# Latent attention: the causal mask is added by VectorE, divisors are inverted ahead of the maxima, and values are projected in other turns

## What was changed

The product with the mask on TensorE, which closed each unit's scores, is gone. VectorE adds the mask to the diagonal block of each head, in place in the PSUM bank, for both twins, and then takes both maxima. On VectorE the reciprocals of the turn before come first in a turn; they stood behind the maxima. The moments of the next sequence move from turn 0 to turn 1, the scaling from turn 1 to 2, its transpose (xnT) from turn 1 to 2 and its latent product (latT) from turn 2 to 3. The four value projections move from turns 0 and 3 (two each) to turns 1 and 2 (one each, first half of the heads) and turn 0 of the next step (two, second half). GpSimd's small roots stand behind its products.

```diff
-    projected_at = {0: ["v0.0", "v1.0"], 3: ["v0.1", "v1.1"]}
+    projected_at, late_projected_at = {1: ["v0.0"], 2: ["v1.0"]}, {0: ["v0.1", "v1.1"]}
     factors_at = {0: "k1", 3: "k3"}
-    front_at = {1: ["xnT"], 2: ["latT"], 3: ["q0"], 4: ["k0", "q1", "k1"], 5: ["q2", "k2", "q3", "k3"]}
-    front_jobs = [job for i in sorted(front_at) for job in front_at[i]]
+    early_at = {3: ["latT"]}
+    front_at = {2: ["xnT"], 3: ["q0"], 4: ["k0", "q1", "k1"], 5: ["q2", "k2", "q3", "k3"]}
+    MOMENTS, SCALE = 1, 2
+    front_jobs = [job for at in (early_at, front_at) for jobs in at.values() for job in jobs]
+    late_jobs = [*late_values_at.values()] + [job for jobs in late_projected_at.values() for job in jobs]
...
     for i in range(turns):
         act_order += ["s" + name for name in twins(i)]
         act_order += [at[i] for at in (values_at, late_values_at) if i in at]
-        act_order += projected_at.get(i, []) + front_at.get(i, [])
+        for at in (early_at, projected_at, late_projected_at, front_at):
+            act_order += at.get(i, [])
...
         to_act = Ring(act_banks, sem("act_filled"), sem("act_drained"), act_order, front_jobs,
-                      late_values_at.values())
+                      late_jobs)
         to_dve = Ring(dve_banks, sem("dve_filled"), sem("dve_drained"), dve_order, [],
                       ["pT" + name for name in late_units] + ["out"])
+        masked = Count(sem("masked"), units)
         maxed = Count(sem("maxed"), units)
         turned = units[-2 * DIVIDE:] + units[:-2 * DIVIDE]
         inverted = Count(sem("inverted"), turned, [], units[-2 * DIVIDE:])
...
                 def step(front, back, done):
                     for i in range(turns):
-                        if front and i == 0 and not front.first:
-                            norm.rsqrt(pool, "", front)
-                        if done and i == OUT + 1 and not done.last:
-                            norm.rsqrt(pool, "y", done)
                         j, seq = lagging(i, DIVIDE, turns, back, done)
                         for name in twins(j) if seq else []:
...
                             nc.gpsimd.tensor_tensor(
                                 p, p, sums[:, at, 0:len(hs)].unsqueeze(2)
                                 .broadcast_to((P, len(hs), P * (t + 1))), ALU.mult).then_inc(divided.sem, 1)
+                        if front and i == MOMENTS and not front.first:
+                            norm.rsqrt(pool, "", front)
+                        if done and i == OUT and not done.last:
+                            norm.rsqrt(pool, "y", done)
...
             def _(dve):
+                def masked_(name, back):
+                    t, hs = unit(name)
+                    to_act.wait_filled(dve, "s" + name, back)
+                    last = to_act.bank("s" + name, back)[:, :].rearrange("p (h j) -> p h j", h=len(hs))[:, :, P * t:]
+                    nc.vector.tensor_tensor(last, last, c["mask_rows"][:, 0:len(hs), :], ALU.add)\
+                        .then_inc(masked.sem, 1)
+
+                def maximum(name, back):
+                    hs = unit(name)[1]
+                    dve.wait_ge(masked.sem, masked.done(name, back))
+                    nc.vector.tensor_reduce(
+                        neg_max[:, units.index(name), 0:len(hs)],
+                        to_act.bank("s" + name, back)[:, :].rearrange("p (h j) -> p h j", h=len(hs)),
+                        AX.X, ALU.max, negate=True).then_inc(maxed.sem, 1)
+
                 def step(front, back, done):
                     for i in range(turns):
-                        if front and i == 1 and not front.first:
-                            norm.pre_scaled(dve, front, x, to_act)
-                        for name in twins(i) if back else []:
-
-                            t, hs = unit(name)
-                            to_act.wait_filled(dve, "s" + name, back)
-                            nc.vector.tensor_reduce(
-                                neg_max[:, units.index(name), 0:len(hs)],
-                                to_act.bank("s" + name, back)[:, :].rearrange("p (h j) -> p h j", h=len(hs)),
-                                AX.X, ALU.max, negate=True).then_inc(maxed.sem, 1)
                         j, seq = lagging(i, DIVIDE, turns, back, done)
                         for name in twins(j) if seq else []:
                             at, heads = units.index(name), len(unit(name)[1])
                             to_act.wait_drained(dve, "s" + name, seq)
                             nc.vector.reciprocal(sums[:, at, 0:heads], sums[:, at, 0:heads])\
                                 .then_inc(inverted.sem, 1)
-                        if front and i == 0 and not front.first:
+                        if front and i == MOMENTS and not front.first:
                             if front.second:
                                 leaving_stage.wait_over(dve)
                             norm.pre_moments(dve, front, x)
+                        if front and i == SCALE and not front.first:
+                            norm.pre_scaled(dve, front, x, to_act)
+                        for name in twins(i) if back else []:
+                            masked_(name, back)
+                        for name in twins(i) if back else []:
+                            maximum(name, back)
                         j, seq = lagging(i, LAG, turns, back, done)
                         for name in twins(j) if seq else []:
                             job = "pT" + name
@@ -1873,6 +1889,17 @@
                             bias=neg_max[:, at, s:s + 1], accum_out=sums[:, at, s:s + 1])
                     ins.then_inc(to_act.drained.sem, 1)
 
...
-                        for job in projected_at.get(i, []) if back else []:
-                            t, half = int(job[1]), int(job[3])
-                            to_act.wait_filled(act, job, back)
-                            nc.scalar.copy(v[:, t, 8 * half:8 * half + 8, :],
-                                           to_act.bank(job, back)[:, :].rearrange("p (h d) -> p h d", h=8))\
-                                .then_inc(to_act.drained.sem, 1)
+                        for job in early_at.get(i, []) if front else []:
+                            factor_taken(job, front)
+                        for at, seq in ((projected_at, back), (late_projected_at, done)):
+                            for job in at.get(i, []) if seq else []:
+                                t, half = int(job[1]), int(job[3])
+                                to_act.wait_filled(act, job, seq)
+                                nc.scalar.copy(v[:, t, 8 * half:8 * half + 8, :],
+                                               to_act.bank(job, seq)[:, :].rearrange("p (h d) -> p h d", h=8))\
+                                    .then_inc(to_act.drained.sem, 1)
...
                     width = P * (t + 1)
                     for name in names:
                         to_act.wait_free(pe, "s" + name, back)
-                    for s in range(len(unit(names[0])[1])):
+                    heads = len(unit(names[0])[1])
+                    for s in range(heads):
                         for name in names:
                             h = unit(name)[1][s]
                             rows = slice(LD * (h % 2), LD * (h % 2) + LD)
-                            nc.tensor.matmul(to_act.bank("s" + name, back)[:, width * s:width * s + width],
+                            ins = nc.tensor.matmul(to_act.bank("s" + name, back)[:, width * s:width * s + width],
                                              qT[u][rows, h // 2, P * t:P * t + P],
-                                             kT[u][rows, h // 2, 0:width], start=s == 0, stop=False)
-                    for name in names:
-                        heads = len(unit(name)[1])
-                        last = to_act.bank("s" + name, back)[:, :].rearrange("p (h j) -> p h j", h=heads)
-                        nc.tensor.matmul(last[:, :, width - P:width], c["ident_bf"][:, :],
-                                         c["mask_rows"][:, 0:heads, :], start=False, stop=True)\
-                            .then_inc(to_act.filled.sem, 1)
+                                             kT[u][rows, h // 2, 0:width], start=s == 0, stop=s == heads - 1)
+                            if s == heads - 1:
+                                ins.then_inc(to_act.filled.sem, 1)
...
-                        for job in projected_at.get(i, []) if back else []:
-                            project_values(job, back)
+                        for job in early_at.get(i, []) if front else []:
+                            project(job, front)
+                        for at, seq in ((projected_at, back), (late_projected_at, done)):
+                            for job in at.get(i, []) if seq else []:
+                                project_values(job, seq)
                         if done and i == OUT:
                             to_dve.wait_free(pe, "out", done)
```

(27 more changed lines are left out.)

## What the kernel has to compute

```python
x = x + _layernorm(_L0_attn_ref(_layernorm(x), ...))
x = x + _layernorm(_L0_ffn_ref(_layernorm(x), ...))
x = x + _layernorm(_L1_attn_ref(_layernorm(x), w_kv_down, w_kv_up, w_q, w_out))
x = x + _layernorm(_L1_ffn_ref(_layernorm(x), ...))

def _L1_attn_ref(x, w_kv_down, w_kv_up, w_q, w_out):   # x: 32 sequences x 256 x 128
    kv = (x @ w_kv_down) @ w_kv_up                     # latent 128, then 2 * 1024
    k, v = kv[..., :1024], kv[..., 1024:]              # 16 heads of 64
    q = x @ w_q
    att = einsum('bqhd,bkhd->bhqk', q, k) * 64 ** -0.5
    att = where(causal, att, -inf)
    y = einsum('bhqk,bkhd->bqhd', softmax(att, -1), v)
    return y @ w_out
```

## Where the time went without the edit

| | |
|---|---|
| time, median of three (lowest to highest) | 3978.16 us (3973.5 to 3980.18) |
| the profiled execution | 3973.63 us, span 3971.5 us |
| busy over the span | PE 95%, PEld 74%, DVE 73%, ACT 67%, POOL 49% |
| 2700 to 3100 us, within the latent layer: busy | PE 391.52, PEld 301.93, DVE 233.48, ACT 251.54, POOL 155.46 of 400 us |
| the same stretch: granted clock | 1.00 |
| latent layer, first to last score product | 2334.1 to 3469.4 us |
| score products of one step's turns 0 to 5 begin at | 2615.52, 2619.74, 2624.71, 2629.06, 2637.72, 2644.23 us |
| the exponentials of the step's turns 0, 1 and 2 begin at | 2617.77, 2622.96, 2626.82 us |

### Profiler output for the unedited kernel

The page is one execution under the profiler, slowest core; times in us unless marked ns, Lnnn a source line. Parts: engine busy times, 40 slices in busy tenths (PEclk is TensorE's granted clock), DMA queues, the critical chain, the costliest instruction groups (busy, mean ns, idle before and its releaser), DMA issues. The chain is left out here.

```text
span 3971.5 us, 104003 instructions
## 1 busy us (share of the span) xinstructions
PE 3785.7 (95%) x34715; PEld 2920.3 (74%) x34969; DVE 2903.3 (73%) x7014; ACT 2675.5 (67%) x6409; POOL 1950.3 (49%) x1930
## 2 busy tenths in 40 slices
PE   7999999989999999999998999999999999999999
PEld 5777777757777765777776567777777777789998
DVE  6899999878888856888886855565556555656666
ACT  7999999858888843888886356666666666633333
POOL 4666666667777722677674433343334333411111
PEclk9999999989999999999999999999999999999999
DMA  3000000000000010000000100000000000000000
GB/s 107 1 0 0 0 0 0 1 19 24 20 20 24 20 29 20 17 13 13 16 13 19 31 26 1 0 0 0 0 0 0 0 0 0 0 6 9 9 9 9
DMA packets 69052, 47.64 MB, mean 12 GB/s; under 512 B 38361, under 2 KB 57953, under 8 KB 68833
## 3 DMA queue, kind: packets, MB, share of 16 engines
q1 hardware_dynamic: 68960, 46.43, 4.6%
HBM read 12.62 MB, written 4.19 MB: 4 GB/s over the span
## 5 line engine op out<-in xcount | busy, mean ns | idle before, releaser
L1870 ACT ACTIVATE l_probs<-l_act,l_neg_max 128x128 f32<-128x128 f32 (+1 forms) x1024 | 415.5, 425 | 273.9 <-DVE l_neg_max L1819 271.3
L1798 POOL TENSOR_TENSOR l_probs<-l_probs,l_sums 128x512 f32<-128x512 f32 x384 | 391.1, 1040 | 366.9 <-DVE l_sums L1827 366.9
L614 POOL TENSOR_TENSOR t_probs<-t_probs,t_neg_max 128x512 f32<-128x512 f32 x384 | 391.0, 1039 | 251.6 <-DVE t_neg_max L683 251.5
L1819 DVE TENSOR_REDUCE l_neg_max<-l_act 128x2 f32<-128x512 f32 (+1 forms) x384 | 247.0, 684 | 353.9 <-PE l_act L1982 161.1
L2196 ACT ACTIVATE e_hT<-e_act 128x512 f32<-128x512 f32 x256 | 152.7, 597 | 285.4 <-PE e_act L2217 285.4
L673 DVE SCALAR_TENSOR_TENSOR t_probs<-t_tanh_qk,scalars_sb,t_dve 128x512 f32<-128x512 f32 x384 | 269.9, 744 | 66.9 <-ACT t_tanh_qk L782 35.9
L1083 POOL TENSOR_TENSOR w_invQ<-w_lengthsQ,minus_half 128x16 f32<-128x16 f32 x64 | 243.9, 3811 | 87.3 <-DVE w_lengthsQ L1156 87.3
L1070 POOL TENSOR_TENSOR w_swappedQ<-w_rawQ,w_table 128x512 f32<-128x512 f32 x128 | 162.0, 1286 | 242.5 <-ACT w_rawQ L1268 242.5
L2229 PEld LDWEIGHTS e_dve<-e_sb,e_hT 128*128 128x128 f32 x2048 | 268.7, 191 | 16.1 <-ACT e_hT L2196 3.0
L2229 PE MATMUL e_dve<-e_sb,e_hT 128*128 128x128 f32 x2048 | 269.9, 275 | 2.5 <-ACT e_hT L2196 2.5
L2217 PE MATMUL e_act<-e_xnT,e_sb 128*128 128x256 f32 x1024 | 265.8, 382 | 0.0
(11 more groups left out here) (257 smaller groups left out, 10325.4 us busy)
## 6 DMA issues: line engine op xcount, KB each, us to landing
w_v_mid<-w_v SPq DMA_DIRECT2D x128, 130.0 KB, 2.3
z<-w_z_copy SPq DMA_DIRECT2D x32, 128.0 KB, 2.0
h<-z SPq DMA_DIRECT2D x32, 128.0 KB
out<-x_sb SPq DMA_DIRECT2D x32, 128.0 KB, 1.8
h<-z SPq DMA_DIRECT2D x32, 127.0 KB
wqkv_sb<-L_ffn_wqkv SPq DMA_DIRECT2D x2, 768.0 KB, 6.9
kv_up_sb<-L_attn_w_kv_up SPq DMA_DIRECT2D x1, 1024.0 KB, 9.7
e_sb<-L_ffn_w SPq DMA_DIRECT2D x1, 1024.0 KB, 5.6
```

The lines of the kernel that those rows point to most:

```text
L614: nc.gpsimd.tensor_tensor(p, p, neg_max[:, j, 0:len(gs)].unsqueeze(2) .broadcast_to((P, len(gs), P * (t + 1))), ALU.add).then_inc(shifted. ...
L1798: nc.gpsimd.tensor_tensor(p, p, sums[:, at, 0:len(hs)].unsqueeze(2) .broadcast_to((P, len(hs), P * (t + 1))), ALU.mult).then_inc(divided.s ...
L1819: nc.vector.tensor_reduce(neg_max[:, units.index(name), 0:len(hs)], to_act.bank("s" + name, back)[:, :].rearrange("p (h j) -> p h j", h=le ...
L1870: ins = nc.scalar.activation(probs[:, at % SLOTS, s * width:(s + 1) * width], bank[:, s * width:(s + 1) * width], ACT.Exp, bias=neg_max[:, ...
```

## Forecast, written ahead of the run

TensorE was taken to set the latent layer's pace. Each step would gain 2.5 us and lose about 4.0 us, some 47 us over 31 steps, giving 4025 us, range 3962 to 4066.

## Timing with the edit

The kernel now needs 0.91% more time.

The kernel took 4014.40 us (median of six runs, 4012.24 to 4020.20), the kernel before 3979.17 us in the same comparison; the ratio is 1.0091, 95% interval 1.0081 to 1.0102: slower by about 35 us. The profiled execution took 4012.24 us, span 4010.5 us.

A forecast was written before the change was run, and what follows sets the result against it.

The forecast's parts named there:

- TensorE sets the pace: Latent layer: TensorE is busy for 391.52 of 400 us, and a step takes 36.08 us.
- the removed mask product is worth 1.7 us of a step: Latent layer: mask costs TensorE about 0.4 us in each of two four-head turns, 0.2 us in each of four others.
- Two full adds cost about 1.3 us: VectorE, turns 0 and 3: one add with two inputs takes 744 ns; two, overlapped, about 1.3 us.
- the exponentials come a good 1 us later: Turns 0 and 3: maxima and exponentials come a good 1 us later because of the two full adds on VectorE.
- Inverting first ends the wait for GpSimd in turn 1: Turn 1: early reciprocals should end TensorE's wait for GpSimd, gaining about 0.8 us a step.
- Turn 1's products wait for the value copies of turn 0: Copies end near 7.1 us after turn 0's start; TensorE needs them near 5.8 us: 1.4 us lost.
- The bank for turn 3's scores comes 0.8 us late: VectorE's serial chain in turns 1 and 2, ahead of masks and maxima, frees this bank about 0.8 us late.
- The output product waits 1.8 us for its bank: Turn 3: bank emptied about 4.6 us after the scores begin, TensorE there after 2.8 us: 1.8 us lost.
- The sum: Latent layer: a step gains 2.5 and loses about 4.0 us; over 31 steps some 47 us, 4025 us in all.

## Looking back

### Why the prediction was right, and where a term was off

The main cause: the two adds per turn on VectorE (1.30 us together for four-head units, 0.75 us for two-head units) stand between scores and maxima, in a serial chain scores, adds, maxima, exponentials, reciprocals, adds, copies that TensorE waits for. In turns 0 to 3 this chain had been about as long as TensorE's work (the longest wait in its list was 0.4 us); now it is longer. From turn 0's scores to the output product of turn 3 it takes 19.10 us; with the mask put back on TensorE and all else as changed 17.54 us, and that kernel took 3976.48 us, level with before; with the mask left out altogether 16.58 us, and 3935.23 us in all. The adds cost 2.54 us of a step, the mask on TensorE 1.32 us: the difference, 1.22 us in 31 steps, is 38 us, and 35 us were measured. The adds' whole price falls in the first half of a step: from the output product of turn 3 to the next turn 0 it takes 18.16 us with the adds and without any mask. And 2.40 of the 2.54 us are the adds of the two turns of four heads, 1.20 us each; in the order of the kernel after those of turns 1 and 2 delay TensorE by only 0.13 us.

Contention with GpSimd is not part of the adds' price: two full adds took 1.30 us in turn 0, with GpSimd idle, and 1.30 us in turn 3, during its product. By the Trainium skill, "SBUF — State Buffer", section "SBUF: two separate sides", VectorE and GpSimd shut each other out only where the VectorE operation is in a two-port mode or has two SBUF inputs; the add has one of its inputs in PSUM, and the trace agrees, with 1.30 us both times.

Point by point:

- TensorE sets the pace, so the removed mask product is worth 1.7 us of a step. Right in kind, a little large: turns 0, 4 and 5 lost 0.39, 0.17 and 0.17 us; with two turns of the first kind and four of the second that is 1.46 us.
- Two full adds cost about 1.3 us, and the exponentials come a good 1 us later. Right for the adds, 1.30 us; the exponentials of turn 0 come 0.86 us later, since the mask product in front of them is gone.
- Inverting first ends the wait for GpSimd in turn 1. Right: in the trace after there is none. But it came with the new wait for the value copy at the same place and gained nothing on balance: with the mask on TensorE all the other changes together came out level with the old order (36.05 and 36.08 us a step), and with the reciprocals put behind the maxima again the ordinary step stayed at 37.25 us.
- Turn 1's products wait for the value copies of turn 0, 1.4 us. Right: 1.23 us between products, 1.44 us for the weight load.
- The bank for turn 3's scores comes 0.8 us late. This term was mis-sized: the weight load waited 0.31 us and the products about 0.1 us. The forecast added this wait in full to the 1.4 us of turn 1. But the two paths, through TensorE and through VectorE and ScalarE, run side by side: TensorE, held up in turn 1, comes to turn 3 when the bank is all but free.
- The output product waits 1.8 us for its bank. Right: 1.56 us, and 0.2 us for the latent product just ahead of it.
- The sum: 1.5 us a step and 4025 us were forecast, 1.19 us and 4014.4 us measured. The bank term was about 0.7 us too large, and a mask product worth 1.46 instead of 1.7 us hid part of that.
- What a sum of single waits does not tell: the waits cannot be removed one by one. With the value projections back in their old turns the wait of turn 1 was gone and the kernel still took 4011.45 us, since the time came back at the transposes of turns 2 and 3. With one projection moved in front of the output product, which leaves the wait of turn 1 as it is, it took 3986.55 us. The chain decides when the output product starts; what helped was work that TensorE could do before that, or a shorter chain.

### What to carry to other kernels

Before moving work from the busiest engine to one with free time, ask whether the other engine's operation would stand between a producer and its next consumer: VectorE was idle for two fifths of the time before the change, and 1.3 us taken from TensorE came back as 2.5 us. When several waits appear behind one another, look for the chain that they share: measure from the first event to the last one (18.8 to 19.1 us in every kernel with the adds, wherever the waits stood) before adding them up. If TensorE must wait for such a chain, move independent products to just ahead of the wait; that took back 25 of the 35 us lost.

### What the runs showed of the hardware

The granted clock can fall behind an idle time of less than 2 us, and not in every repetition. With the reciprocals put behind the maxima again and all else as in the kernel after, TensorE stood idle for 1.91 us ahead of the output product in every step, and in six of 31 steps the product then took 5.46 us instead of 3.83 (in turn 1 of each step it had stood idle for 0.34 and 0.64 us). These are that product in a long step, and the windows over it (stretch, its length, then busy us of PE, PEld, DVE, ACT, POOL, and granted clock, DMA share, GB/s):

```profile
2456.54 5.46 PE L2037 MATMUL l_dve<-l_out_sb,l_yT 128*128 128x128 f32 x32 [1.91 <-DVE l_pT L1853]
```

```profile
2455.00:2456.50 1.50, 0.00 (x0) 0.00 (x0) 1.50 (x6) 1.38 (x8) 0.66 (x1) 1.00 0.03 11
...
2457.00:2459.00 2.00, 2.00 (x12) 2.00 (x11) 0.01 (x1) 1.29 (x7) 0.88 (x1) 0.50 0.00 0
```

A clock of 0.50 is 1.2 GHz of 2.4. The loss is 1.63 us for each long step, 10 us in all; that kernel stood 47 us above before and the kernel after 35 us, so the clock is most of the difference. With only the mask moved to VectorE and everything else as in the kernel before, eight steps were long, behind idle times of 1.68 and 0.34 us in turn 1; the products with values that follow took 2.67 us there and 1.53 us in an ordinary step:

```profile
2562.87 0.66 PE L1944 MATMUL l_dve<-ident_sb,l_probs 128*128 128x128 f32 x4 [1.68 <-POOL l_probs L1799]
2563.86 1.11 PE L1944 MATMUL l_dve<-ident_sb,l_probs 128*128 128x128 f32 x4 [0.34 <-POOL l_probs L1799]
2564.91 2.67 PE L1966 MATMUL l_act<-l_pT,l_v 128*64 128x128 f32 x24
```

The kernel after, with 1.23 and 1.56 us, has no long step. The Trainium skill, "TensorE: Matmul & The Clock Gate", section "What's actually happening", gives this gate two rates, 1.2 and 2.4 GHz, and the windows above agree: 0.50 and 1.00.

VectorE's scaling of two normalised tiles (SBUF to SBUF) took 1.86 us in the kernel after, beside GpSimd's product, and 0.60 us with the reciprocals behind the maxima, where GpSimd had just finished:

```profile
2711.08 2.04 POOL L1799 TENSOR_TENSOR l_probs<-l_probs,l_sums 128x512 f32<-128x512 f32 x2 [1.93 <-DVE l_sums L1837]
2711.34 1.86 DVE L201 TENSOR_SCALAR t_xn<-x_sb,t_mv,t_rstd 128x128 f32 x2
```

```profile
2711.46 0.70 POOL L187 TENSOR_TENSOR t_rstd<-t_var,minus_half 128x2 f32<-128x2 f32 x1
2712.28 0.60 DVE L201 TENSOR_SCALAR t_xn<-x_sb,t_mv,t_rstd 128x128 f32 x2 [1.94 <-POOL t_rstd L187]
```

In that kernel the scaling began 0.37 us later in the step and still ended about 0.9 us earlier. That fits turn 2, which was 0.14 us shorter there, but no run changed the scaling by itself.
